# A gated-scan and ternary block: weights scaled by a bound on their rows, B before A, and the preparation laid over more beats

## The chip, the cores and the metric

The kernel runs on one core of a Trainium2 chip. The core has five engines with a queue of instructions each, which meet only through semaphores: TensorE (PE in the profile), VectorE (DVE), ScalarE (ACT), GpSimd (POOL) and SyncE (SP), which here issues all DMA transfers. The metric is the time of one execution on the device in microseconds (us).

## The reference, cut to what matters

The input x has 2 sequences of 8192 rows of 512 numbers. Two blocks follow each other, each added to its input:

```
n = layernorm(x)                         # plain, without weight
xn = layernorm(n) * ln_w + ln_b
alpha = sigmoid(xn @ Wa.T + ba)          # gate, 512 states
u     = xn @ WB.T + bB
h[t]  = alpha[t] * h[t-1] + u[t]         # scan along the rows
y     = h @ WC.T + bC + D * n
x1    = x + layernorm(y)

z  = layernorm(x1)
xh = z @ Hadamard(512)
xq = round(xh / step) * step             # 4 bits, step from the row's largest value
wq = ternary(FW) * scale                 # scale from the row's mean magnitude
out = x1 + layernorm(xq @ wq.T)
```

All weights are 512 x 512, and all of them are prepared inside the kernel: scaled into a good range for 16-bit numbers, transposed, and split into a high and a low 16-bit part (the main products are sums of three f16 products).

## The kernel before

The 16384 rows are 128 tiles of 128 rows; four tiles of one sequence and then four of the other make a group of `G = 4` each. The whole kernel is a software pipeline of 144 beats (`beats`), written out in full: in beat s, each engine works on several tiles at once, the normalization of tile s-1, the projections of step s-5, the scan of s-6, the state projection of s-9, and so on to the store of s-16. Each engine's instructions stand in the order of its own `beat` function; there is no scheduler.

A step t of the scan is one block of 128 states over the four tiles of a group. PE first projects it (`project`): 12 products for U into the PSUM bank UU (L538), then 12 for the gate into AL (L538). ACT evicts UU with a scale and a bias (L745) and AL through the sigmoid (L756), DVE runs the scan (L379), ACT and POOL split the result into a high and a low f16 part (L715, L840). There is one bank UU, so PE's U of step t waits until the scan of step t-1 has read it (`wait(pe, scan_done, k0 + t5)`). After four steps, `project_states` (L551, L556) makes the tile's y in a bank YY.

A tile comes in by way of DVE statistics (L426, L435), POOL's power -0.5 (L856), DVE's `nb_x` (L367), the normalization n on ACT (L729) with its high part (L740), POOL's low part (L848) and a DMA transpose on SP (L923). POOL's product with D, `dx` (L837), holds the buffer of n, which has two places.

**The preparation** stands at the end of the beats 0 to 10 (`prepare(s)` of each engine) in the same queues. POOL multiplies each row of Wa and then of WB by ln_w (`products`, L781); DVE takes each row's largest magnitude (L218) and a scale from it (L223 to L227); ACT scales the rows (L608); PE transposes them with an identity (L497); ACT takes the high part out of PSUM (L641), DVE the low part (L247). In beat 3, POOL multiplies both matrices by ln_b (L787, eight instructions), ACT and DVE sum the rows (L618, L240), ACT also sums squares for the rows' norms, and the norms and biases give a bound `sig` on the states (L253 to L263). In beat 4, WC is transposed, scaled by `sig` (L650), and the largest value of all partitions is found: `wc_scale` takes it per partition (L269, L271) and waits for POOL's `partition_all_reduce` (L797, `common_top`). Beat 5 makes WC's high and low parts (L656, L287), beat 6 the bias row bC in three bf16 parts (L295 to L303, eight DVE instructions of 512 columns) and the first ternary row block; the other three (L317, L318) stand in beats 7 and 8. PE turns them in beats 9 and 10.

Of the kernel before, what the change touches and what calls it, by code (L numbers as in the profile page):

```python
# [29 lines left out]
P = 128  # L30
# [11 lines left out]
LAST = 16  # L42
ROUND_BEATS = 16


def gated_scan_ternary_block(nc, x, Wa, ba, WB, bB, WC, bC, D, lw, lb, FW, ident, signs, out):
# [11 lines left out]
    with ExitStack() as ctx:  # L58
# [6 lines left out]
        def sem(name):  # L65
# [32 lines left out]
        ones16 = sb("ones16", [P, P], BF16)  # L98
# [33 lines left out]
        cols = sb("cols", [P, 24, C])  # L132
        (ba_c, bB_c, baw, bBw, bap, bBp, rmA, rmB, wiA, wiB, saA, saB, ssq, nrm, ab, sig, isig,
         su, bu, asum, sc, hp, hn, swc) = [cols[:, n, :] for n in range(24)]
        one = sb("one", [P, 8])
        top, gtop, ginv, Gp, btop, iGp, EGp = [one[:, n:n + 1] for n in range(7)]
        b_left, b_part = ob[:, 3, :], ob[:, 2, :]
        b_half = sb("b_half", [P, DM], BF16)
# [4 lines left out]

        def turned(n):

            return (FF0, FF1, XH, TB)[n % 4] if n < 3 * C else (FF0, FF1)[n % 2]
# [10 lines left out]
        (lw_loaded, ident_loaded, row_loaded, d_loaded, wc_loaded, fw_loaded, memset_done, prep_v, wl_done, w_scaled,  # L157
         w_turned, w_hi, w_lo, wlb_done, sums_done, norms_done, top_done, wc_hi, bnx_done, aggx_done, tx_done,
# [5 lines left out]
            "lw_loaded", "ident_loaded", "row_loaded", "d_loaded", "wc_loaded", "fw_loaded", "memset_done", "prep_v",  # L164
            "wl_done", "w_scaled", "w_turned", "w_hi", "w_lo", "wlb_done", "sums_done", "norms_done", "top_done",
            "wc_hi", "bnx_done", "aggx_done", "tx_done", "pows_done", "nbx_done", "er_done", "gr_done",
# [6 lines left out]
        def wait(eng, s, count):  # L173

            if not isinstance(count, int) or count > 0:
                eng.wait_ge(s, count)

        def live(k0, tile):

            return not isinstance(k0, int) or 0 <= k0 + tile < TILES  # L180

        def first(k0):

            return isinstance(k0, int) and k0 == 0
# [14 lines left out]
        BIAS_SUMS, SQUARES, MAGNITUDES = C, 2 * C, 3 * C  # L199
# [4 lines left out]
        def _(dve):  # L204
            dve.wait_ge(memset_done, 6)
# [8 lines left out]
            def top_of_rows(first, W_l, rm, blocks):  # L214

                for j in blocks:
                    dve.wait_ge(wl_done, first + j + 1)
                    step(nc.vector.tensor_reduce(rm[:, j:j + 1], W_l[:, j, :], AX_X, ALU.max,  # L218
                                                 apply_absolute_value=True))
# [9 lines left out]
            def whole_bias_A():  # L229

                dve.wait_ge(row_loaded, 3 * 16)
# [4 lines left out]
            def whole_bias_B():  # L236

                for j in range(C):
                    dve.wait_ge(wlb_done, C + j + 1)
                    step(nc.vector.tensor_reduce(bBw[:, j:j + 1], WB_raw[:, j, :], AX_X, ALU.add))  # L240
                step(nc.vector.tensor_tensor(bBp, bBw, bB_c, ALU.add))

            def low_parts(first, WT):

                for j in range(C):
                    dve.wait_ge(w_hi, first + j + 1)
                    nc.vector.tensor_tensor(WT[:, 1, :, j * P:(j + 1) * P],  # L247
                                            turned(first + j)[:, :].rearrange("p (c n) -> p c n", c=C),
                                            WT[:, 0, :, j * P:(j + 1) * P], ALU.subtract).then_inc(w_lo, 1)

            def state_scales():
# [14 lines left out]
            def wc_scale():  # L266
# [7 lines left out]
                ready["top"] = count[0]  # L274
                dve.wait_ge(top_done, 1)
                step(nc.vector.tensor_scalar(gtop, gtop, TOP_FLOOR, None, ALU.max))
                step(nc.vector.reciprocal(ginv, gtop))
                step(nc.vector.tensor_scalar(ginv, ginv, W_TOP, None, ALU.mult))
                step(nc.vector.tensor_scalar(Gp, gtop, 1.0 / W_TOP, None, ALU.mult))
                step(nc.vector.reciprocal(iGp, Gp))  # L280
                step(nc.vector.tensor_scalar(EGp, iGp, iGp, EPS, ALU.mult, ALU.mult))
                ready["ginv"] = count[0]
# [76 lines left out]
            def beat(k0, s):  # L359
# [110 lines left out]
                if first(k0):  # L470
                    prepare(s)
# [484 lines left out]
```

## Time and profile before

| | |
|---|---|
| median of 3 runs | 1321.85 us (1321.46 to 1323.83) |
| the profiled execution | 1322.95 us |
| its span in the trace | 1320.6 us |
| PE busy | 1222.9 us (93%) |
| DVE busy | 1199.3 us (91%) |
| POOL busy | 1044.5 us (79%) |
| ACT busy | 1020.3 us (77%) |
| PE in 40 slices of 33 us (busy tenths) | 2259999999999999999999999999999999999963 |

The span is the time from the first to the last instruction on the core; what lies around it, 2.35 us, is the start and the end of the execution. A slice of 9 means that the engine was busy for 90% or more of it. A busy PE is not yet PE at its peak, since matmuls overlap; its granted clock is told apart from it (1.00 is 2.4 GHz, 0.50 is 1.2 GHz).

### The profile page before, as it was taken

What the parts mean: (1) busy time and instruction counts of PE and PEld (TensorE: products, weight loads), DVE (VectorE), ACT (ScalarE), POOL (GpSimd) and SP (SyncE); (2) the same over time, 40 slices, a digit from 0 to 9 for tenths busy, and PEclk for the clock granted to TensorE, in tenths of its full rate; (3) what the DMA queues carried; (4) which work ended last, traced back from release to release, by engine and by line L of the source; (5) the groups of instructions that cost most, each with busy time, mean ns of one, the idle gap of its engine ahead of it and who ended that gap; (6) DMA issues with size and microseconds to landing.
All of it is one profiled execution on the core that took longest, in us unless ns stands there. A gap on an engine that the chain in (4) does not pass through costs nothing.

```text
span 1320.6 us, 22594 instructions
## 1 busy us (share of the span) xinstructions
PE 1222.9 (93%) x6344; PEld 586.7 (44%) x6344; DVE 1199.3 (91%) x3273; ACT 1020.3 (77%) x1715; POOL 1044.5 (79%) x1198
## 2 busy tenths in 40 slices
PE   2259999999999999999999999999999999999963
PEld 2124444444444444444444444444444444444421
DVE  4475899999999999999999999999999999999886
ACT  4445788888888888888888888888888888888763
POOL 5556888888888888888888888888888888888652
PEclk9979999999999999999999999999999999999986
DMA  7012465665656566666566565656556565655233
GB/s 239 18 33 57 100 138 121 134 123 130 133 123 132 121 136 121 136 122 131 128 127 133 120 135 120 138 121 132 127 126 135 121 133 120 138 121 118 72 80 88
DMA packets 381085, 157.84 MB, mean 120 GB/s; under 512 B 345504, under 2 KB 345632, under 8 KB 380960
## 3 DMA queue, kind: packets, MB, share of 16 engines
q1 hardware_dynamic: 380960, 156.41, 54.7%
q8 instruction: 50, 0.82, 0.3%
q14 instruction: 75, 0.61, 0.2%
HBM read 38.90 MB, written 33.55 MB: 55 GB/s over the span
## 4 chain that ended last, share of the span: by engine, by line
PE 89%; DVE 3%; POOL 3%; issue 2%; DMA 1%; ACT 1%; POOLq 0%; SPq 0%; DVEq 0%; ACTq 0%
PE YY L556 25%; PE UU L538 25%; PE AL L538 25%; PE FF L568 8%; PE XH L592 4%; PE YY L551 2%; POOL xt L781 1%; POOL hf L787 1%; DMA zT<-z 1%; POOL rs L856 1%; DVE hf L379 0%; DMA hf<-in_L_attn_W_alpha_w_dram 0%; ACT n L729 0%; POOL n L848 0%; POOL dx L837 0%
## 5 line engine op out<-in xcount | busy, mean ns | idle before, releaser
L538 PE MATMUL UU<-nT,WBT 128*128 128x512 f16 x1536 | 360.5, 385 | 40.9 <-issue 22.3
L556 PE MATMUL YY<-WCT,hT 128*128 128x512 f16 x1536 | 356.5, 382 | 0.0
L538 PE MATMUL AL<-nT,WaT 128*128 128x512 f16 x1536 | 352.8, 379 | 0.0
L538 PEld LDWEIGHTS UU<-nT,WBT 128*128 128x128 f16 x1536 | 151.7, 99 | 228.0 <-issue 32.1
L837 POOL TENSOR_TENSOR dx<-n,Dbc 128x512 f32<-128x512 f32 x128 | 164.4, 1285 | 98.7 <-DVE YY L397 91.1
L538 PEld LDWEIGHTS AL<-nT,WaT 128*128 128x128 f16 x1536 | 150.5, 98 | 182.3 <-issue 2.1
L556 PEld LDWEIGHTS YY<-WCT,hT 128*128 128x128 f16 x1536 | 151.3, 99 | 169.4 <-issue 5.0
L856 POOL TENSOR_TENSOR rs<-ve,pw 128x4 f32<-128x4 f32 x142 | 144.5, 1018 | 63.0 <-DVE ve L461 59.6
L749 ACT ACTIVATE xt<-xt,t_y 128x512 f32<-128x512 f32 x128 | 92.4, 722 | 99.2 <-DVE t_y L453 99.1
L840 POOL TENSOR_TENSOR hT<-hf,hT 128x512 f16<-128x512 f32 x128 | 148.2, 1158 | 19.9 <-ACT hT L715 19.9
L848 POOL TENSOR_TENSOR n<-n 128x512 f16<-128x512 f32 x128 | 147.9, 1155 | 15.4 <-ACT n L740 15.4
L379 DVE TENSOR_TENSOR_SCAN hf<-al,hf,UU 128x512 f32<-128x512 f32 x120 | 152.6, 1271 | 0.0
L756 ACT ACTIVATE al<-AL,cols 128x512 f32<-128x512 f32 x128 | 99.5, 777 | 53.6 <-PE AL L538 53.6
L568 PE MATMUL FF<-ternT,qT 128*128 128x512 f16 x512 | 133.9, 385 | 7.2 <-DMA qT<-q 7.2
L825 POOL TENSOR_TENSOR w<-xt 128x256 f32<-128x256 f32 x128 | 92.9, 726 | 39.7 <-DVE xt L468 39.7
L720 ACT ACTIVATE ob<-xt,t_f 128x512 f32<-128x512 f32 x128 | 92.4, 722 | 33.5 <-DVE t_f L391 33.2
L724 ACT ACTIVATE qm<-XH,qi 128x512 f32<-128x512 f32 x128 | 87.9, 687 | 36.9 <-DVE qi L405 36.9
L413 DVE SCALAR_TENSOR_TENSOR FF<-FF,qs,swbc 128x512 f32<-128x512 f32 x128 | 97.1, 758 | 17.1 <-PE FF L568 3.8
L729 ACT ACTIVATE n<-xt,nb_x,rs 128x512 f32<-128x512 f32 x128 | 102.7, 802 | 12.7 <-DVE nb_x L367 12.7
L745 ACT ACTIVATE UU<-UU,cols 128x512 f32<-128x512 f32 x128 | 95.9, 750 | 14.1 <-PE UU L538 14.1
L397 DVE SCALAR_TENSOR_TENSOR YY<-YY,gr,dx 128x512 f32<-128x512 f32 x128 | 97.1, 759 | 4.9 <-PE YY L556 4.3
L832 POOL TENSOR_TENSOR WC_raw<-w 128x256 f32<-128x256 f32 x128 | 92.8, 725 | 10.0
(137 smaller groups left out, 2156.6 us busy)
## 6 DMA issues: line engine op xcount, KB each, us to landing
xt<-in_L_attn_x_dram SPq DMA_DIRECT2D x128, 256.0 KB, 3.2
out_dram<-ob SPq DMA_DIRECT2D x128, 256.0 KB, 3.3
nT<-n SPq DMA_TRANSPOSE x128, 3.1
zT<-z SPq DMA_TRANSPOSE x128, 3.0
qT<-q SPq DMA_TRANSPOSE x128, 2.4
hf<-in_L_attn_W_alpha_w_dram SPq DMA_DIRECT2D x4, 256.0 KB, 4.7
hf<-in_L_attn_W_B_w_dram SPq DMA_DIRECT2D x4, 256.0 KB, 7.2
WC_raw<-in_L_attn_W_C_w_dram SPq DMA_DIRECT2D x1, 1024.0 KB, 8.1
```

Of the source, the lines that this page charges most:

```text
L379: nc.vector.tensor_tensor_scan(hf[:, (t6 // G) % 2, t6 % G, :], al[:, t6 % 2, :], UU[:, :], start, ALU.mult, ALU.add).then_inc(scan_done, 1)
L397: nc.vector.scalar_tensor_tensor(out=YY[t10 % 2][:, :], in0=YY[t10 % 2][:, :], scalar=gr[:, t10 % SS, :], in1=dx[:, t10 % DXS, :], op0=ALU ...
L413: nc.vector.scalar_tensor_tensor(out=FF[t14 % 2][:, :], in0=FF[t14 % 2][:, :], scalar=qs[:, t14 % SS, :], in1=swbc[:, :], op0=ALU.mult, op ...
L538: last = nc.tensor.matmul(bk[:, :], WT[:, wh, c, (a % G) * P:(a % G + 1) * P], nT[:, i_par, nh, c, :], start=p == 0 and c == 0, stop=p == ...
L556: last = nc.tensor.matmul(YY[n % 2][:, :], hT[:, par, hh, c, i * P:(i + 1) * P], WCT[:, wh, c, :], start=False, stop=c == C - 1 and hh == 1)
L568: last = nc.tensor.matmul(FF[t14 % 2][:, :], qT[:, t14 % 2, c * P:(c + 1) * P], ternT[:, c, :], start=c == 0, stop=c == C - 1)
L729: nc.scalar.activation(n1[:, t1 % 2, :], xt[:, t1 % XS, :], ACT.Identity, bias=nb_x[:, t1 % SS, :], scale=rs[:, t1 % SS, 0:1]).then_inc(n1 ...
L756: nc.scalar.activation(al[:, t5 % 2, :], AL[:, :], ACT.Sigmoid, bias=bap[:, t5 % G:t5 % G + 1], scale=saA[:, t5 % G:t5 % G + 1]).then_inc( ...
L837: nc.gpsimd.tensor_tensor(dx[:, t2 % DXS, :], n1[:, t2 % 2, :], Dbc[:, :], ALU.mult).then_inc(dx_done, 1)
L840: nc.gpsimd.tensor_tensor(hT[:, (t6 // G) % 2, 1, t6 % G, :], hf[:, (t6 // G) % 2, t6 % G, :], hT[:, (t6 // G) % 2, 0, t6 % G, :], ALU.sub ...
L848: nc.gpsimd.tensor_tensor(n16[:, t1 % 2, 1, :], n1[:, t1 % 2, :], n16[:, t1 % 2, 0, :], ALU.subtract).then_inc(lo1_done, 1)
L856: nc.gpsimd.tensor_tensor(rs[:, s % SS, :], ve[:, s % SS, :], pw[:, 0:4], ALU.pow).then_inc(pows_done, 1)
```

## The change

- **Scales from a bound.** A row's largest magnitude is taken from the raw weight and multiplied by the largest magnitude of ln_w (`lmx`): a bound on the scaled row instead of its own maximum. POOL's eight products with ln_w go. ln_w itself is applied when a turned block leaves PSUM: then its index lies along the partitions, and it is the scale of ACT's eviction (`high_parts`) and the scalar of DVE's low part. For that a column form `lwc` of ln_w is loaded, the 12th transfer of SP's queue, on the same semaphore as the row form.
- **A bound without norms.** `sig` comes from the same bound times 512; ACT's sums of squares and POOL's power of them go.
- **B first.** WB is loaded, scaled and turned ahead of Wa. The turns of Wa go into other banks (UU, AL, YY0, YY1), and all 16 transposes of a matrix stand by row block.
- **More beats.** A's maxima stand in beats 2 and 3, its scaling and turning, all bias sums and the state scales in beat 4, WC's turns in 5, its maximum and POOL's all-reduce in 6, the scales in 7, WC's low part and the bias row in 8, the ternary blocks in 9 to 11, their turns in 11 and 12, the row of scales in 13.
- **Two banks for U at the start.** Steps 1 and 3 use YY1 (`state_bank`), so the first four U wait for the scan one step further back.
- **The bias row** is cast on ACT into one tile whose rows 0, 32 and 64 a matrix `pick` selects; two DVE subtractions of 64 and 32 partitions stand between the casts. The diagonal of scales moves from DVE to ACT.
- POOL's powers and low parts stand first in the beats 0 to 4; the loads of tiles 8 to 11 are issued together in beat 5.

The rest of the diff renames (a running offset `k0`, always 0, is taken out).

```diff
+        def state_bank(t):
+            return YY1 if t < G and t % 2 else UU
...
+            def top_of_lw():
+                dve.wait_ge(lw_loaded, 2 * 16)
+                step(nc.vector.tensor_reduce(lmx, lwb, AX_X, ALU.max, apply_absolute_value=True))
...
-                step(nc.vector.tensor_scalar(rm, rm, TINY, None, ALU.max))
+                step(nc.vector.tensor_scalar(rm, rm, lmx, TINY, ALU.mult, ALU.max))
...
+                for c in range(C):
+                    dve.wait_ge(w_hi, first + c + 1)
+                    nc.vector.scalar_tensor_tensor(out=WT[:, 1, c, :], in0=turned(first + c)[:, :], scalar=lwc[:, c:c + 1],
+                                                   in1=WT[:, 0, c, :], op0=ALU.mult, op1=ALU.subtract).then_inc(w_lo, 1)
...
-                dve.wait_ge(norms_done, 1)
-                step(nc.vector.tensor_tensor(nrm, nrm, rmB, ALU.mult))
-                step(nc.vector.scalar_tensor_tensor(out=sig, in0=nrm, scalar=SQ * 1.001, in1=ab,
+                step(nc.vector.scalar_tensor_tensor(out=sig, in0=rmB, scalar=DM * 1.001, in1=ab,
...
+            def bias_left(k):
+                b = P >> k
+                dve.wait_ge(bias_cast, k)
+                step(nc.vector.tensor_tensor(bCb[:b, :], bCb[:b, :], bC16[:b, :], ALU.subtract))
...
+                elif s == 6:
+                    wc_top()
+                elif s == 7:
+                    wc_scale()
+                elif s == 8:
+                    wc_low()
+                    bias_left(1)
+                    bias_left(2)
+                elif s == 9:
+                    tern_scales()
+                    tern(0)
+                elif s == 10:
+                    tern(1)
+                    tern(2)
+                elif s == 11:
+                    tern(3)
...
-                    wait(pe, scan_done, k0 + t5)
+                    wait(pe, scan_done, t5 - 1 if t5 < G else t5)
...
-                    project(UU, WBT, t5, (t5 // G) % 2, U_done)
+                    project(state_bank(t5), WBT, t5, (t5 // G) % 2, U_done)
...
                 if s == 0:
-                    products(wa_loaded, Wa_raw, Wa_l)
+                    bias_products(wb_loaded, WB_raw, WB_b)
                     pool.wait_ge(d_loaded, 16)
-                elif s == 1:
-                    products(wb_loaded, WB_raw, WB_l)
-                elif s == 3:
-                    bias_products(Wa_raw, 0, C)
-                    bias_products(WB_raw, 0, C)
-                    norms()
                 elif s == 4:
+                    bias_products(wa_loaded, Wa_raw, Wa_b)
+                elif s == 6:
                     common_top()
```

On POOL, the place of the all-reduce (the second ISA row; the ISA rows before and after it have no operand and load the code of the instruction that follows) in the kernel before, from the last products of the preparation on (`n` is a tile's low part, `rs` its powers, `hT` a scan's low part):

```order
L787 TENSOR_TENSOR hf<-hf,ob 128x512 x3
L792 TENSOR_TENSOR cols<-cols,pw 128x4 [waits sums_done]
L837 TENSOR_TENSOR dx<-n,Dbc 128x512 [waits n1_done]
L848 TENSOR_TENSOR n<-n 128x512 [waits n_turned1,hi1_done]
L856 TENSOR_TENSOR rs<-ve,pw 128x4 [waits tx_done]
L797 ISA
L797 ISA one<-one 128x1 [waits prep_v]
L837 ISA
L837 TENSOR_TENSOR dx<-n,Dbc 128x512 [waits n1_done]
L848 TENSOR_TENSOR n<-n 128x512 [waits n_turned0,hi1_done]
L856 TENSOR_TENSOR rs<-ve,pw 128x4 [waits tx_done]
```

and in the changed kernel:

```order
L871 TENSOR_TENSOR dx<-n,Dbc 128x512 [waits prep_v,n1_done]
L874 TENSOR_TENSOR hT<-hf,hT 128x512 [waits hhi_done]
L846 TENSOR_TENSOR n<-n 128x512 [waits n_turned1,hi1_done]
L838 TENSOR_TENSOR rs<-ve,pw 128x4 [waits tx_done]
L811 ISA
L811 ISA one<-one 128x1 [waits prep_v]
L871 ISA
L871 TENSOR_TENSOR dx<-n,Dbc 128x512 [waits n1_done]
L874 TENSOR_TENSOR hT<-hf,hT 128x512 [waits hhi_done]
L846 TENSOR_TENSOR n<-n 128x512 [waits n_turned0,hi1_done]
L838 TENSOR_TENSOR rs<-ve,pw 128x4 [waits tx_done]
```

The all-reduce stands two beats later: before, no scan's low part (`hT`) stands ahead of it, now one does, and the power that follows it is that of tile 7 instead of tile 5.

On PE, from the turns of WC to the first state projection, before (U goes to UU, the gate to AL):

```order
L497 MATMUL TB<-I128,WC_raw 128x128 x4
L538 MATMUL UU<-nT,WBT 128x512 x12
L538 MATMUL AL<-nT,WaT 128x512 x12
L538 MATMUL UU<-nT,WBT 128x512 x12
L538 MATMUL AL<-nT,WaT 128x512 x12
```

and in the changed kernel:

```order
L548 MATMUL UU<-nT,WBT 128x512 x12
L548 MATMUL AL<-nT,WaT 128x512 x12
L510 MATMUL FF0<-I128,WC_raw 128x128 x4
L510 MATMUL FF1<-I128,WC_raw 128x128 x4
L510 MATMUL XH<-I128,WC_raw 128x128 x4
L510 MATMUL TB<-I128,WC_raw 128x128 x4
L548 MATMUL YY1<-nT,WBT 128x512 x12
L548 MATMUL AL<-nT,WaT 128x512 x12
```

WC's turns now follow the first step's two projections, and the second step's U goes to YY1. In both kernels five such pairs come before the first state projection into YY0.

## Rows read from the trace of the kernel before

**Rows 1.** Busy time by stretch: from:to, then each engine, PEclk, DMA share, GB/s.

```profile
600.00:700.00 100.00, 100.00 (x531) 48.00 (x529) 97.02 (x271) 82.93 (x140) 84.13 (x97) 1.00 0.62 130
```

**Rows 2.** The chain that ended last, in order of time: start, us, what.

```profile
105.31 2.76 PE UU L538 x12
```

**Rows 3.** Timeline, POOL: start, us, engine, line, out<-in, count, [idle before <-releaser].

```profile
52.59 1.15 POOL L848 TENSOR_TENSOR n<-n 128x512 f16<-128x512 f32 x1 [2.86 <-ACT n L740]
53.70 1.00 POOL L856 TENSOR_TENSOR rs<-ve,pw 128x4 f32<-128x4 f32 x1
60.45 0.38 POOL L797 PARTITION_ALL_REDUCE one<-one  x1 [5.75 <-issue]
68.39 2.99 POOL L837 TENSOR_TENSOR dx<-n,Dbc 128x512 f32<-128x512 f32 x1 [7.56 <-issue]
...
72.45 1.06 POOL L856 TENSOR_TENSOR rs<-ve,pw 128x4 f32<-128x4 f32 x1
73.50 1.25 POOL L837 TENSOR_TENSOR dx<-n,Dbc 128x512 f32<-128x512 f32 x1
```

**Rows 4.** Timeline, DVE, from the all-reduce's inputs to the bias row.

```profile
57.17 0.69 DVE L271 TENSOR_REDUCE one<-bCb 128x1 f32<-128x512 f32 x1
...
67.90 2.35 DVE L287 SCALAR_TENSOR_TENSOR WCT<-xt,one,WCT 128x2048 f16<-128x2048 f32 x1 [4.47 <-ACT WCT L656]
...
73.62 0.21 DVE L367 TENSOR_SCALAR nb_x<-mv_x,rs 128x1 f32<-128x1 f32 x1 [3.36 <-POOL rs L856]
73.75 1.21 DVE L379 TENSOR_TENSOR_SCAN hf<-al,UU 128x512 f32<-128x512 f32 x1
...
75.92 1.21 DVE L295 TENSOR_SCALAR ob<-bCb,one 128x512 f32<-128x512 f32 x1
```

**Rows 5.** Timeline, PE, projections after the stall and the first state projection.

```profile
62.02 3.14 PE L538 MATMUL AL<-nT,WaT 128*128 128x512 f16 x12
75.02 5.14 PE L538 MATMUL UU<-nT,WBT 128*128 128x512 f16 x12 [9.85 <-DVE hf L379]
...
110.72 2.75 PE L556 MATMUL YY<-WCT,hT 128*128 128x512 f16 x12
```

**Rows 6.** DMA issues of the first 40 us: queue, count, KB each, median us to landing.

```profile
nT<-n SPq DMA_TRANSPOSE x3, 3.1
...
cols<-in_L_attn_W_alpha_b_dram SPq DMA_DIRECT2D x1, 2.0 KB, 6.0
cols<-in_L_attn_W_B_b_dram SPq DMA_DIRECT2D x1, 2.0 KB, 6.9
```

**Rows 7.** Timeline, SP: the issue of the tenth transfer.

```profile
5.45 0.45 SPq L884 DMA_DIRECT2D cols<-in_L_attn_W_alpha_b_dram  x1
```

**Rows 8.** Timeline, ACT: scaling of rows, a tile's n and high part, scaled evictions.

```profile
12.50 2.56 ACT L608 ACTIVATE xt<-xt,cols 128x512 f32<-128x512 f32 x4 [10.50 <-DVE cols L225]
14.97 0.80 ACT L729 ACTIVATE n<-xt,nb_x,rs 128x512 f32<-128x512 f32 x1
15.79 0.63 ACT L740 ACTIVATE n<-n 128x512 f16<-128x512 f32 x1
...
52.41 1.25 ACT L650 ACTIVATE xt<-FF,cols 128x512 f32<-128x512 f32 x2
```

**Rows 9.** Busy time by stretch, 75 to 77 us, columns as in the first group.

```profile
75.00:77.00 2.00, 1.98 (x5) 0.74 (x6) 1.93 (x5) 1.96 (x3) 1.15 (x1) 0.50 0.06 13
```

**Rows 10.** Timeline, DVE: ternary row blocks, POOL idle and busy; a later row's end.

```profile
84.31 0.49 DVE L317 TENSOR_SCALAR ob<-FW_raw,cols 128x512 f32<-128x512 f32 x1
84.83 0.75 DVE L318 SCALAR_TENSOR_TENSOR FW_raw<-FW_raw,cols,ob 128x512 f32<-128x512 f32 x1
...
87.93 1.21 DVE L317 TENSOR_SCALAR ob<-FW_raw,cols 128x512 f32<-128x512 f32 x1
89.17 1.59 DVE L318 SCALAR_TENSOR_TENSOR FW_raw<-FW_raw,cols,ob 128x512 f32<-128x512 f32 x1
...
118.40 0.75 DVE L468 SCALAR_TENSOR_TENSOR xt<-YY,rs_y,xt 128x512 f32<-128x512 f32 x1 [0.79 <-ACT xt L749]
```

More of the change, by code:

```diff
@@ L42 @@
 LAST = 16
+MEMSETS = 6
 ROUND_BEATS = 16
@@ L173, in wait, with live, rows @@
         def wait(eng, s, count):
-            if not isinstance(count, int) or count > 0:
+            if count > 0:
                 eng.wait_ge(s, count)
[L178 to L184, printed above, removed]
+        def live(tile):
+            return 0 <= tile < TILES
         def beats(eng, beat, last=LAST):
             for s in range(TILES + last):
-                beat(0, s)
-        def rows(k0, n):
+                beat(s)
+        def rows(n):
             half = n // (2 * G)
-            return (n // G) % 2, k0 * (P // 2) + half * GT + (n % G) * P
+            return (n // G) % 2, half * GT + (n % G) * P
         block = ctx.enter_context(nc.Block())
-        BIAS_SUMS, SQUARES, MAGNITUDES = C, 2 * C, 3 * C
+        BIAS_SUMS, MAGNITUDES = C, 2 * C
         ready = {}
@@ L622, in bias_sums, with high_parts @@
-            def bias_sums():
-                act.wait_ge(wlb_done, C)
-                row_sums(ACT.Copy, Wa_raw, baw, range(C))
-            def squares():
-                act.wait_ge(w_scaled, 2 * C)
-                row_sums(ACT.Square, WB_l, ssq, range(C), 1.0 / W_TOP)
-            def magnitudes(*blocks):
+            def high_parts(first, WT):
+                act.wait_ge(lw_loaded, 2 * 16)
+                for c in range(C):
+                    act.wait_ge(w_turned, first + c + 1)
+                    nc.scalar.activation(WT[:, 0, c, :], turned(first + c)[:, :], ACT.Copy,
+                                         scale=lwc[:, c:c + 1]).then_inc(w_hi, 1)
@@ L634, in magnitudes @@
+            def bias_sums():
+                for j in range(C):
+                    act.wait_ge(wlb_done, C + j + 1)
+                    if j:
+                        act.wait_ge(sums_done, j)
+                    nc.scalar.activation(al[:, 1, :], Wa_b[j], ACT.Copy, accum_out=baw[:, j:j + 1]).then_inc(sums_done, 1)
+            def magnitudes():
                 act.wait_ge(fw_loaded, 2 * 16)
-                row_sums(ACT.Abs, FW_raw, asum, blocks)
-            def high_parts(first, WT):
+                act.wait_ge(w_lo, 2 * C)
@@ L639, in high_parts @@
                 for j in range(C):
[L640 to L643 removed]
+                    act.wait_ge(sums_done, C + j)
+                    nc.scalar.activation(YY0[:, :], FW_raw[:, j, :], ACT.Abs, accum_out=asum[:, j:j + 1]).then_inc(sums_done, 1)
@@ L657, in wc_high, with bias_first, bias_rest, diagonal @@
                                      WC_s.rearrange("p c d -> p (c d)"), ACT.Copy, scale=ginv).then_inc(wc_hi, 1)
+            def bias_first():
+                nc.scalar.activation(bCb[:, :], bCb[:, :], ACT.Copy, scale=ginv).then_inc(bias_scaled, 1)
+                act.wait_ge(bias_scaled, 1)
+                nc.scalar.activation(bC16[:, :], bCb[:, :], ACT.Copy).then_inc(bias_cast, 1)
+            def bias_rest():
+                for k in (1, 2):
+                    b = P >> k
+                    act.wait_ge(prep_v, ready["left", k])
+                    nc.scalar.activation(bC16[:b, :], bCb[:b, :], ACT.Copy).then_inc(bias_cast, 1)
+            def diagonal():
+                act.wait_ge(prep_v, ready["swc"])
+                for j in range(C):
+                    nc.scalar.activation(swbc[:, j * P:(j + 1) * P], I128[:, :], ACT.Copy,
+                                         scale=swc[:, j:j + 1]).then_inc(diag_done, 1)
             def tern_out(a, b):
@@ L864, in _, with load @@
         def _(sp):
-            def load(k0, n):
-                b, t0 = rows(k0, n)
-                wait(sp, final_done, k0 + n - XS + 1)
+            def load(n):
+                b, t0 = rows(n)
+                wait(sp, final_done, n - XS + 1)
                 sp.dma_start(xt[:, n % XS, :], x[b, bass.ds(t0, P), :]).then_inc(x_loaded[n % XS], 16)
```

647 lines of the change are left out of this document (316 added, 331 removed).

## The prediction, made before the run

> **What bounds the kernel now.** I read the page's slices first: PE is at 9 in all slices but the first three and the last two. The busy time by stretch says the same of the middle: from 600 to 700 us PE is busy for all 100, DVE for 97.0 [rows 1]. In that loop the change alters no instruction and no wait (from the 16th beat on the order is the same), nor in the tail. So only the start can move the time, and the question is when PE becomes full. The chain of waits, read in order of time, answers it: it leaves PE for the last time at length before the U of step 4, which starts at 105.31 [rows 2]; from there to the tail it is almost all PE, apart from 0.75 us at the turn of the scales, which both kernels have. The sum below is therefore the new start of U(4), plus what PE then loses until its queue is full.
>
> The timelines show what holds U(4) at 105.31. POOL's power of tile 4 ends at 54.70. Then POOL does nothing useful until 60.45, does the all-reduce in 0.38, and again nothing until 68.39 [rows 3]: before and after this one instruction it spends 5.75 and 7.56 us for which the trace names no releaser, and the order of instructions has a code load (ISA) at both places. The power of tile 5 ends only at 73.51, and DVE, whose first instruction of beat 6 needs it, starts at 73.62 with `nb_x` and then the first scan [rows 3, 4]. So at 73.5 not one scan is done, and four scans stand between there and U(4), each taking turns with a U and a gate of PE and with DVE's preparation (the bias row alone begins with 1.21 us and has eight such instructions [rows 4]). That takes 105.31 - 73.51 = 31.8 us.
>
> **The change part by part.** I follow the changed order with durations of the rows; from here on all times after "new" are worked out.
>
> *To the all-reduce.* POOL's products with ln_w no longer stand ahead of the maxima, but DVE's first step now waits for both forms of ln_w. The column form is transfer 12. The tenth is issued at 5.45, 0.45 each [rows 7], so it is issued at about 6.0 less what a shorter queue saves, say 5.8; the two such columns of before landed 6.0 and 6.9 after issue [rows 6]: 11.8 to 12.7, and I take 12.0, since the 6.0 was that of the first. Then five reductions at 0.69 and three column steps at 0.21 [rows 4], 4.1: new 16.1. ACT scales B, 2.56, then tile 0's n and high part, 0.80 + 0.63 [rows 8]: 20.1. Four high parts of B at 0.62 (1.25 for two scaled evictions [rows 8]), then tile 1's n: 24.0. From here a loop is closed, because n has two places and `dx` frees one: POOL's low part 1.15 and `dx` 1.25 [rows 3], ACT's 1.43, three times with the last `dx` left out: 24.0 + 2.40 + 1.43 + 2.40 + 1.43 + 1.15 = 32.8, and the transpose lands 3.1 later [rows 6]: U(0) starts at 35.9. A's scaling, turns and parts stand beside this on ACT and PE (2.56 + 2.5 after 31.7, so 36.8) and are needed by the gate, not by U(0). U(0) 5.14 and the gate 3.14 [rows 5]: 44.2. WC's four scaled evictions follow the gate's sigmoid (as long as one, 0.62): 47.3. Then on ACT a scan's high part 0.63 and tile 5's n, 1.43; on POOL its low part 1.15 and the power 1.00: 51.5. A hand-over costs up to 0.11 (73.51 to 73.62 [rows 3, 4]), and there are about a dozen; with 0.5 for them, POOL meets the all-reduce at **52.0** instead of 54.70. Its input (a reduction of four blocks, at about 2.35 like the other instruction of that size [rows 4], and small steps) is ready at about 51, so it does not wait for that. The small additions here (three memsets of one row, the scalar operand of the low parts, transposes by row block) lie beside these waits; between nothing and one such DVE instruction, 0.7 us each, they cost nothing unless DVE becomes late, and DVE waits for POOL's power at each of these beats.
>
> *The stall itself* stays: 5.75 + 0.38 + 7.56 [rows 3]. After it come `dx`, one scan's low part, tile 6's low part and the power of tile 7. The `dx` of before took 2.99 [rows 3], but it ran beside DVE's WC low part from 67.90 to 70.25 [rows 4] and ended 1.13 after it; DVE is idle there now, so I take the 1.25 of the next one. New: 52.0 + 13.7 + 1.25 + 1.15 + 1.15 + 1.00 = 70.3 against 73.5. The Trainium skill (GPSIMD Engine Reference, Architecture) gives 5.95 us for the first call of freshly loaded code, with no instruction shown for it; by it both loads would be 11.9 instead of 13.3, and U(4) 1.4 earlier. The rows show one load each way, so I keep 13.3.
>
> *After the stall* is where the time comes from. U and gate of the steps 0 to 3 no longer need the scans in between, so PE has done all four pairs by about 63 while POOL was stalled, and scans 0 and 1 are done too. Left are scan(2) and scan(3). DVE: `nb_x` 0.21 and scan 1.21 [rows 4], 71.8; the statistics of tile 8 (0.96, from 74.96 to 75.92 [rows 4]), 72.8. WC's low part, 2.35, meets POOL's: ACT's high part of scan 2 (0.63) and POOL's low part (1.15) end at 73.6, so 73.6 to 76.0; then POOL's low part of tile 7 to 77.1 and its transpose to 80.2. DVE's first subtraction (0.69, as a reduction of as many columns), ACT's cast 0.63, the second subtraction 0.69: 79.1; `nb_x` and scan(3): 80.6. U(4) needs both tile 7's transpose and scan(3): **80.7**. If DVE and POOL did not exclude each other there, it would be 1.9 less, 78.8: 72.8 + 2.35 + 0.69 + 0.63 + 0.69 + 0.21 + 1.21 = 78.6 and a hand-over. The Trainium skill (SBUF — State Buffer, SBUF: two separate sides) lets a DVE instruction with two SBUF inputs and a GpSimd one that reads SBUF run only one after the other; the 2.99 of `dx` is what the rows have for it, and 80.7 goes by that.
>
> So U(4) starts 105.3 - 80.7 = 24.6 us sooner: 2.7 before the stall, 0.5 in it, 21.4 after it.
>
> *What is given back.* PE idles from 63 to 80.7. After an idle of 9.85 a U took 5.14, at a granted clock of 0.50 (1.2 GHz) [rows 5, 9]; before, U(4) takes 2.76 [rows 2]: 2.4. Then the ternary blocks: two of them now stand in DVE's beat 10, between the finished YY(0) and scan(5). YY(0) ends at 80.7 + 5.1 + 2.7 + 2.8 = 91.2 and PE wants U(6) after U(5), gate and YY(1), 8.0 later (2.6 to 2.75 each [rows 5]), at 99.2. DVE finishes tile 0's x1 5.7 after YY(0) (from 113.47 to 119.15 [rows 5, 10]), at 96.9. A ternary block took 1.24 with POOL idle and 2.80 with POOL busy [rows 10]; one of each, then 1.4 for `nb_x` and the scan: 102.4. PE waits 3.2 (1.6 to 4.7 by the two ends). One more wait I see, the first XH for its transpose behind ACT's ternary evictions: 0.8.
>
> **The sum**: 24.6 - 2.4 - 3.2 - 0.8 = 18.2. The profiled execution took 1322.95 (span 1320.6 and 2.35 around it); it lay 1.1 above the median of the runs. New: 1304.7 in that execution's terms, **1303.7** as a median.
>
> **Rivals.** (1) *More is given back*: DVE's ternary blocks are all slow, and PE, stopping for over 2 us in several beats, runs each first U at the lower clock. 4.7 for U(6), 2.4 twice more, 2 for U(7) and XH: 2.4 + 4.7 + 4.8 + 2 = 13.9, a gain of 10.7, 1311. For it speaks that DVE's 2.80 came whenever POOL was busy [rows 10]; against, that DVE has less to do in these beats than in the loop.
> (2) *Less is given back*: DVE and POOL pass each other and the ternary blocks are quick: U(4) at 78.8, waits 1.6 and none for XH: 26.5 - 2.4 - 1.6 = 22.5, 1299.
> (3) *The change doesn't do what it says*: the wait for the column of ln_w holds B back so long that the steps 2 and 3 fall behind the stall again. It would have to land 18 us later, near 30; the two such columns landed within 6.9 [rows 6]. No change, 1322.
> (4) *Slower*: the loop. DVE is idle for 3.0 of 100 us there [rows 1], with PE's 49 matmuls a beat and 531 seen about 9.2 us a beat, so 0.28 a beat. The start sets anew at which point of a beat POOL's and DVE's instructions meet. If one DVE instruction more per beat is held as the ternary ones are (1.59 instead of 0.75 [rows 10]), DVE needs 0.56 a beat more than PE: over 115 beats 64 us, less 18: 1368. It decides from 0.28 + 18.2 / 115 = 0.44 us a beat on. Against it: a late DVE makes PE late, which moves the meeting point back, and nothing in the loop's order changed.
>
> **How the numbers follow.** Forecast 0.60 (1299 to 1309), (1) 0.19, (2) 0.13, (3) 0.03, (4) 0.05. The range leaves out (3), (4) and the far ends of (1) and (2): 1296 to 1314. Less than 0.2% (2.6 us) can't be told from no change: faster 0.92, same 0.03, slower 0.05.
>
> **What would show it.** In the changed profile: lw's reduction at 12; U(0) near 36; POOL's idle stretches around the all-reduce from 52 to 66; PE's first eight projections done by 64 and then idle; U(4) near 81 and at the lower clock; a PE wait of 2 to 5 us ahead of U(6); the loop unchanged. I am wrong if U(4) starts after 90, if the loads are not twice there, or if PE waits in the loop.

## The result and the profile after

The changed kernel takes 1303.41 us (median of 4 runs, 1302.03 to 1305.01) against 1321.65 (4 runs, 1321.38 to 1323.83): ratio 0.9859, 95% interval 0.9842 to 0.9876. The forecast was 1303.7, in a range of 1296 to 1314. Its profiled execution took 1303.0, with a span of 1300.9.

The stretch that answers to [rows 1] (stretch, its length, busy time of PE, PEld, DVE, ACT and POOL, granted clock, DMA share, GB/s) shows the same loop:

```profile
600.00:700.00 100.00, 99.68 (x524) 48.06 (x529) 97.09 (x271) 82.92 (x140) 84.12 (x97) 1.00 0.62 130
```

A beat lasts 9.296 us in both, and the last U starts at 1247.13 before and at 1228.91 after, 18.2 apart. At U(9), the first one behind all preparation, they stand 150.22 to 131.91, 18.3 apart: the gain is made before that and kept. The spans differ by 1.5 more; that is in the tail of these two executions (73.5 us from the last U on, and 72.0) and not in the medians, which differ by 18.24.

The steps of POOL in the changed kernel, against [rows 3] (start, length, engine, line, what it writes from what, idle time ahead and its releaser):

```profile
50.73 1.01 POOL L838 TENSOR_TENSOR rs<-ve,pw 128x4 f32<-128x4 f32 x1
57.42 0.38 POOL L811 PARTITION_ALL_REDUCE one<-one  x1 [5.68 <-issue]
64.68 1.25 POOL L871 TENSOR_TENSOR dx<-n,Dbc 128x512 f32<-128x512 f32 x1 [6.88 <-issue]
...
68.12 1.05 POOL L838 TENSOR_TENSOR rs<-ve,pw 128x4 f32<-128x4 f32 x1
...
72.73 2.94 POOL L846 TENSOR_TENSOR n<-n 128x512 f16<-128x512 f32 x1 [0.21 <-ACT n L765]
```

DVE in the changed kernel, against [rows 4, 10]: the first reduction, what follows the stall, and the two ternary blocks of beat 10:

```profile
11.84 0.69 DVE L222 TENSOR_REDUCE one<-ob 128x1 f32<-128x512 f32 x1 [7.08 <-DMA cols<-in_L_attn_ln_w_dram]
...
69.28 0.21 DVE L379 TENSOR_SCALAR nb_x<-mv_x,rs 128x1 f32<-128x1 f32 x1 [10.28 <-POOL rs L838]
...
71.59 3.07 DVE L304 SCALAR_TENSOR_TENSOR WCT<-xt,one,WCT 128x2048 f16<-128x2048 f32 x1
...
77.83 1.21 DVE L391 TENSOR_TENSOR_SCAN hf<-al,YY 128x512 f32<-128x512 f32 x1
...
94.44 0.48 DVE L328 TENSOR_SCALAR ob<-FW_raw,cols 128x512 f32<-128x512 f32 x1
94.95 1.10 DVE L329 SCALAR_TENSOR_TENSOR FW_raw<-FW_raw,cols,ob 128x512 f32<-128x512 f32 x1
...
96.08 0.83 DVE L328 TENSOR_SCALAR ob<-FW_raw,cols 128x512 f32<-128x512 f32 x1
```

PE in the changed kernel, against [rows 2, 5]: U of the steps 0, 3, 4 and 6, then the three small waits that follow:

```profile
37.06 4.88 PE L548 MATMUL UU<-nT,WBT 128*128 128x512 f16 x12 [1.14 <-DVE WaT L246]
...
56.47 2.75 PE L548 MATMUL YY<-nT,WBT 128*128 128x512 f16 x12
...
79.09 4.36 PE L548 MATMUL UU<-nT,WBT 128*128 128x512 f16 x12 [17.28 <-DVE hf L391]
...
99.48 4.41 PE L548 MATMUL UU<-nT,WBT 128*128 128x512 f16 x12 [2.64 <-DVE hf L391]
...
115.89 0.62 PE L603 MATMUL XH<-S,zT 128*128 128x128 f16 x8 [0.56 <-DMA zT<-z]
...
120.87 2.75 PE L548 MATMUL UU<-nT,WBT 128*128 128x512 f16 x12 [0.67 <-DMA nT<-n]
...
131.04 1.04 PE L579 MATMUL FF<-ternT,qT 128*128 128x512 f16 x4 [0.69 <-ACT swbc L690]
```

This is the forecast's picture: two idle stretches of POOL around the all-reduce, all U of the steps 0 to 3 done before the second of them ends, U(4) released by scan(3), and a wait ahead of U(6). U(4) starts 105.31 - 79.09 = 26.2 sooner. What is given back is read from U(4) to U(9), of before and then of the changed kernel, columns as in the first fence:

```profile
105.31:150.22 44.91, 44.57 (x229) 22.11 (x230) 28.07 (x75) 30.29 (x51) 34.44 (x39) 1.00 0.36 74
```
```profile
79.09:131.91 52.82, 48.04 (x225) 22.74 (x230) 34.89 (x85) 29.78 (x52) 36.01 (x39) 0.94 0.26 58
```

52.82 - 44.91 = 7.9: PE is busy 3.5 longer for the same work, at a lower clock, and idle 4.4 longer. 26.2 - 7.9 = 18.3.

### The profile page after: what moved, and what is told of

It reads as the page before. It is cut to its first block, busy times and chain, and to the rows that moved or that the text cites. A ratio compares the mean times of both kernels' runs of the same rounds, so it can differ in the third digit from the quotient of the medians.

```text
span 1300.9 us, 22509 instructions
## 1 busy us (share of the span) xinstructions
PE 1212.8 (93%) x6278; PEld 583.8 (45%) x6344; DVE 1191.8 (92%) x3266; ACT 1020.9 (78%) x1715; POOL 1034.6 (80%) x1189
## 4 chain that ended last, share of the span: by engine, by line
PE 88%; DVE 3%; issue 3%; ACT 2%; POOL 2%; DMA 2%; SPq 0%; POOLq 0%; ACTq 0%; DVEq 0%
PE YY L567 25%; PE UU L548 25%; PE AL L548 24%; PE FF L579 8%; PE XH L603 4%; PE YY L562 1%; POOL rs L838 1%; DMA zT<-z 0%; DMA qT<-q 0%; POOL dx L871 0%; DMA cols<-in_L_attn_ln_w_dram 0%; POOL n L846 0%; DVE YY L409 0%; ACT n L754 0%; DVE hf L391 0%
## 5 line engine op out<-in xcount | busy, mean ns | idle before, releaser
L548 PE MATMUL UU<-nT,WBT 128*128 128x512 f16 x1512 | 352.3, 383 | 21.7 <-DVE hf L391 19.9
L548 PEld LDWEIGHTS UU<-nT,WBT 128*128 128x128 f16 x1512 | 148.8, 99 | 204.8 <-DVE hf L391 22.2
L480 DVE SCALAR_TENSOR_TENSOR xt<-YY,rs_y,xt 128x512 f32<-128x512 f32 x128 | 96.1, 751 | 6.2 <-ACT xt L774 4.8
```

The source lines that it names most:

```text
L480: nc.vector.scalar_tensor_tensor(out=xt[:, t10 % XS, :], in0=YY[t10 % 2][:, :], scalar=rs_y[:, t10 % SS, :], in1=xt[:, t10 % XS, :], op0=A ...
L548: last = nc.tensor.matmul(bk[:, :], WT[:, wh, c, (a % G) * P:(a % G + 1) * P], nT[:, i_par, nh, c, :], start=p == 0 and c == 0, stop=p == ...
```

## The experiments

What remained open was not whether, but why: the forecast laid 21.4 us on what follows the stall, and could not say how much of that is the second bank, the later place of the all-reduce, or the lighter preparation. All ratios are to the kernel before, run beside the kernel; "to the changed one" is the difference of the ratios times 1322 us. Their intervals are about 0.0015 to each side, 2 us; a difference of two such ratios is uncertain by some 3 us, so that A, B, F and I can't be told from the changed kernel by their time alone. U(4) and U(9) are their starts in the one profiled execution of each kernel.

| kernel | U(4) | U(9) | ratio, 95% interval | to the changed one |
|---|---|---|---|---|
| changed | 79.09 | 131.91 | 0.9859, 0.9842 to 0.9876 | |
| A one bank | 81.32 | 134.21 | 0.9864, 0.9848 to 0.9879 | +0.7 |
| B all-reduce two beats earlier | 80.21 | 132.91 | 0.9869, 0.9852 to 0.9885 | +1.3 |
| C both | 87.40 | 141.51 | 0.9925, 0.9913 to 0.9938 | +8.7 |
| D both, bias row on DVE | 89.54 | 142.47 | 0.9928, 0.9915 to 0.9940 | +9.1 |
| E before, with two banks | 100.84 | 148.61 | 0.9965, 0.9952 to 0.9979 | +14.0 |
| F ln_w's column by itself | 78.84 | 131.53 | 0.9866, 0.9849 to 0.9882 | +0.9 |
| G F and later loads | 76.08 | 128.44 | 0.9828, 0.9814 to 0.9841 | -4.1 |
| H ternary blocks in the stall | 79.14 | 128.41 | 0.9834, 0.9819 to 0.9849 | -3.3 |
| I WC's low part in the stall | 76.84 | 129.89 | 0.9842, 0.9826 to 0.9858 | -2.2 |
| J no all-reduce | 71.71 | 125.64 | 0.9800, 0.9786 to 0.9815 | -7.8 |
| K J, G, blocks in beat 9 | 66.30 | 114.85 | 0.9734, 0.9721 to 0.9747 | -16.5 |
| L K, WC's parts later | 64.74 | 116.26 | 0.9737, 0.9722 to 0.9753 | -16.1 |

**A: one bank for U.**

```diff
-            return YY1 if t < G and t % 2 else UU
+            return UU
...
-                    wait(pe, scan_done, t5 - 1 if t5 < G else t5)
+                    wait(pe, scan_done, t5)
```

> The changed kernel, but every U goes to one PSUM bank and waits for the scan before it, as in the kernel before; all else as changed. Theory A (the gain after the stall comes from scans 0 and 1 standing ahead of the late all-reduce, with the second bank only letting U(3) pass): scans 0 and 1 still end by 54, so U(2) is late by 2.3 at most; U(3) waits for scan(2) at 70.6, takes 4.9 at the lower clock, gate to 78, scan(3) at 81, U(4) at 81 to 82 but at the full clock: 0 to 2 us slower than the changed kernel, 1303.5 to 1305.5. Rival B (the second bank is what brings the gain, since before each scan, U and gate took turns): U(4) after 88, 9 us slower or more, 1312 or above.

PE of this kernel, U of steps 2 to 4:

```profile
54.53 2.76 PE L548 MATMUL UU<-nT,WBT 128*128 128x512 f16 x12 [2.19 <-DVE hf L391]
...
70.48 4.71 PE L548 MATMUL UU<-nT,WBT 128*128 128x512 f16 x12 [10.59 <-DVE hf L391]
...
81.32 4.41 PE L548 MATMUL UU<-nT,WBT 128*128 128x512 f16 x12 [3.55 <-DVE hf L391]
```

As theory A had it: U(2) waits only for scan(1), U(3) for scan(2) behind the stall. U(4) is 2.2 later and U(9) 2.3; in time that is +0.7, within the intervals. The expectation that U(4) would then run at the full clock failed (4.41).

**B: the all-reduce two beats earlier.** The turns of WC, its scaled evictions, the maxima and the all-reduce move to beat 4 on their engines.

```diff
+                    wc_top()          (end of DVE's beat 4)
...
-                elif s == 6:
-                    wc_top()
...
-                elif s == 6:
-                    common_top()
+                    common_top()      (end of POOL's beat 4; PE's turns and ACT's state_scaled() likewise, from 5 to 4)
```

> The changed kernel, but WC's turns and scaled evictions, the maxima and the all-reduce stand two beats earlier, at the place that they had in the kernel before; both banks stay. POOL then waits for the maxima at about 46.5, and its stall ends near 59.5. Theory A (the place of the all-reduce is what brings the gain): all four scans stand behind the stall again, 8 us each as before: U(4) at about 91, 10 to 12 us slower than the changed kernel, 1314. Rival B (the banks bring it): with U and gate not waiting for scans, four scans behind the stall go at POOL's pace of 4.7 a beat: scan(0) at 63, scan(3) at 77 to 79, U(4) at 79 to 82: within 3 us of the changed kernel, 1301 to 1306.

POOL of this kernel:

```profile
47.12 0.38 POOL L808 PARTITION_ALL_REDUCE one<-one  x1 [7.88 <-DVE one L287]
54.49 1.25 POOL L867 TENSOR_TENSOR dx<-n,Dbc 128x512 f32<-128x512 f32 x1 [6.99 <-issue]
```

Rival B was right: four scans behind the stall, and U(4) still at 80.21. The row also shows why the stall is shorter there: POOL came at 39.2, waited 7.88 for the maxima, which DVE had ready at 46.98, and did the all-reduce 0.14 later. The 5.7 that POOL spends ahead of it in the changed kernel, where the input is ready before POOL is, lay under that wait.

**C: both.**

> Both edits at once: one bank for U, and the all-reduce two beats earlier. Theory A: about as the earlier all-reduce alone (1314 if that is right). Rival B: about as the one bank alone. A third view (A and B are one: either the bank or the late all-reduce frees U and gate from the scans, and only without both do the four steps run one after the other): scan(0) at 63, then 8 to 9 us a step: U(4) at 88 to 92, 10 to 13 us slower than the changed kernel, while each edit alone costs under 3.

PE of this kernel, U of steps 1 to 4:

```profile
58.84 4.54 PE L546 MATMUL UU<-nT,WBT 128*128 128x512 f16 x12 [16.36 <-DVE hf L390]
...
68.16 4.24 PE L546 MATMUL UU<-nT,WBT 128*128 128x512 f16 x12 [2.19 <-DVE hf L390]
...
77.40 2.76 PE L546 MATMUL UU<-nT,WBT 128*128 128x512 f16 x12 [2.19 <-DVE hf L390]
...
87.40 5.30 PE L546 MATMUL UU<-nT,WBT 128*128 128x512 f16 x12 [4.65 <-DVE hf L390]
```

The third view was right: now every U waits for the scan before it, 9 to 10 us a step. Each edit alone costs about 1, which can't be told from nothing, both 8.7. Bank and place are two ways to the same thing, and neither is worth anything that these runs could see as long as the other is there.

**D: the bias row back on DVE as well.**

```diff
-                    bias_left(1)
-                    bias_left(2)
+                    bias_rows()       (the eight instructions of the kernel before; ACT's casts go; the rest of the edit is left out)
```

> One bank, the earlier all-reduce, and the row of the bias made by eight DVE instructions as in the kernel before instead of by ACT and two subtractions. If the three account for the 21 us after the stall, with the lighter start for the rest, U(4) comes at 93 to 97 and the time is 14 to 18 us above the changed kernel, 1317 to 1321. If the eight instructions lie beside waits of DVE: within 1 us of the kernel with the first two alone.

POOL, DVE and PE of this kernel:

```profile
46.71 0.38 POOL L817 PARTITION_ALL_REDUCE one<-one  x1 [7.79 <-DVE one L289]
```
```profile
57.63 1.21 DVE L403 TENSOR_TENSOR_SCAN hf<-al,UU 128x512 f32<-128x512 f32 x1
```
```profile
89.54 4.44 PE L559 MATMUL UU<-nT,WBT 128*128 128x512 f16 x12 [6.88 <-DVE hf L403]
```

The first branch missed. The second was met in time, +0.4 to C and within the intervals, but not by its reason: the eight instructions do not lie beside waits, since U(4) is 2.1 later. U(4) and the gate behind it take 1.2 less than in C (YY(0) starts 7.1 after U(4) and not 8.3; U(4) itself takes 4.44 and not 5.30), so that 1.0 is left at U(9).

**E: the second bank in the kernel before**, with `state_bank` and the earlier wait put in there (the scan and ACT's eviction take the bank from it too; left out below).

```diff
-                    project(UU, WBT, t5, (t5 // G) % 2, U_done)
+                    project(state_bank(t5), WBT, t5, (t5 // G) % 2, U_done)
...
-                    wait(pe, scan_done, k0 + t5)
+                    wait(pe, scan_done, t5 - 1 if t5 < G else t5)
```

> The kernel before with the second bank for U alone (steps 1 and 3 into YY1, each U waiting for the scan before the last). Theory (in the kernel before the four steps are held by DVE's own preparation: from 73.62 to U(4) DVE waits only 1.59 us ahead of scan(2) and 2.65 ahead of scan(3), the rest is the bias row, the ternary blocks, the diagonal): U(4) at most 4.2 us sooner, at 101, and 3 to 4 us gained, 0.997 of the kernel before. Rival (the bank is worth here what it was worth in the changed kernel with the earlier all-reduce, 7.5 us): 0.994 or less.

DVE of this kernel, the four scans:

```profile
73.72 1.21 DVE L383 TENSOR_TENSOR_SCAN hf<-al,UU 128x512 f32<-128x512 f32 x1
...
85.72 1.21 DVE L383 TENSOR_TENSOR_SCAN hf<-al,YY 128x512 f32<-128x512 f32 x1
...
93.09 1.21 DVE L383 TENSOR_TENSOR_SCAN hf<-al,UU 128x512 f32<-128x512 f32 x1
...
99.58 1.21 DVE L383 TENSOR_TENSOR_SCAN hf<-al,YY 128x512 f32<-128x512 f32 x1
```

No scan waits any more, and still scan(3) comes at 99.58: from 73.6 on DVE works through its own preparation. U(4) is at 100.84 (101 expected), 4.5 sooner. The gain over the runs is 4.6 us (2.8 to 6.3). The trace does not tie these two numbers together: in this execution, the slowest of the five, U(4) runs at the lower clock (5.30), and at U(9) only 1.6 is left; where the other runs win the rest is not shown. In the kernel before it was thus DVE, not PE's waits, that filled most of the 31.8 us from the stall to U(4). One wait stays in the code here, as in the changed kernel: U(4) waits for scan(3), though with two banks scan(2) is the last to read its own. What that costs was not tried.

**F and G: an earlier start.** F gives ln_w's column its own semaphore; G also issues WC, the bias row and tile 5 behind the transpose of tile 1, the rest of the loads behind that of tile 3.

```diff
-                dve.wait_ge(lw_loaded, 2 * 16)
+                dve.wait_ge(lw_loaded, 16)
...
-                act.wait_ge(lw_loaded, 2 * 16)
+                act.wait_ge(lwc_loaded, 16)
...
+                if s == 2:                                        (G, in SP's beat, behind the transpose of n)
+                    sp.dma_start(WC_raw[:, :, :], ...)
+                    sp.dma_start(bCb[:, :], row(bC))
+                    load(5)
+                if s == 4:
+                    load(6), load(7), FW_raw, S128     (shortened; all of these go from the head of the queue)
```

> The changed kernel, but the column of ln_w has a semaphore of its own, so that DVE's first reduction waits only for the row of ln_w and the evictions alone wait for the column. Theory: the first reduction at 5.5 instead of 11.84, POOL's next bound is the landing of D at 15, so the low part of tile 0 ends at 17.3 instead of 20.9; U(0) at 33.5, the stall and U(4) 3.6 sooner: 1300. Rival (A's loads or the transposes set U(0)): under 1 us, 1303.

> The kernel in which the column of ln_w has its own semaphore (no gain by itself: the first reduction came 6.3 us sooner, U(0) only 0.2), and in which SP issues WC, the row of the bias and tile 5 behind the transpose of tile 1, and tiles 6 and 7, the ternary weights and the signs behind that of tile 3. Theory: there ACT waited 5.02 us for the first transpose, issued at 17.25 behind 4 MB of loads; without them ahead it lands some 3 us after issue, n(2) and n(3) follow at 4 us each, U(0) at 32, and the stall and U(4) come 4.5 to 5 us sooner than in the changed kernel: 1299. Rival (the landing of the later loads holds WC's turns, the magnitudes or a tile's statistics instead): under 2 us gained, 1302 or more.

DVE's first reduction and ACT's high part of tile 2 in F:

```profile
5.71 0.69 DVE L222 TENSOR_REDUCE one<-ob 128x1 f32<-128x512 f32 x1 [1.01 <-DMA ob<-in_L_attn_ln_w_dram]
```
```profile
26.74 0.63 ACT L765 ACTIVATE n<-n 128x512 f16<-128x512 f32 x1 [5.02 <-DMA nT<-n]
```

The first step was 6.1 sooner, U(0) 0.2: F's theory missed. ACT may not overwrite tile 0's n before its transpose has read it, and that transpose, issued at 17.25 behind the loads, ended at 26.7. G, with these loads behind it, has U(0) at 33.16, 3.9 sooner, and POOL done ahead of the stall at 47.96 instead of 51.74, 3.8 sooner; 0.7 of that went into a longer stall (5.98 and 7.33 around the all-reduce). So the rival of F (the transfers) was the cause, and the start is bound by two chains of nearly one length.

**H and I: DVE's preparation into the stall.** H moves the ternary scales and blocks from beats 9 to 11 to the end of beat 7; I moves WC's low part and the two subtractions of the bias there.

```diff
                 elif s == 7:                            (the lines that go from the later beats are left out)
                     wc_scale()
+                    tern_scales()                       (H)
+                    for j in range(C):
+                        tern(j)
+                    wc_low()                            (I, with ACT's bias_rest() behind bias_first())
+                    bias_left(1)
+                    bias_left(2)
```

> The changed kernel, but the scales and all four ternary blocks stand in DVE's beat 7, right behind the scale of WC, where DVE is idle for 10 us while POOL is stalled. Theory (the wait of 2.64 ahead of U(6) and its 1.66 at the lower clock come from the two blocks in beat 10): U(6) waits under 0.6 and takes 2.75, 3.5 to 4.3 us gained: 1299.5. Rival (another of beat 10's instructions comes as late, or the wait comes back at U(7) or U(8)): 0 to 1.5 us gained, 1302.5.

> The changed kernel, but WC's low part and the two subtractions of the bias (with ACT's casts between them) stand in beat 7, in DVE's idle time under the stall, instead of in beat 8. Theory (beside WC's low part POOL's low part of tile 7 took 2.94 instead of 1.15, and both hold scan(3)): that low part ends at 73.8, its transpose lands at 76.9, U(4) at 77.0 instead of 79.1: 2.1 us gained, 1301.3. Rival (the transpose of tile 7 alone sets U(4), or what is gained is waited for at U(6)): none, 1303.4.

PE of H, U of step 6; then POOL's low part of tile 7 and U(4) in I:

```profile
97.63 2.75 PE L545 MATMUL UU<-nT,WBT 128*128 128x512 f16 x12
```
```profile
72.45 1.15 POOL L844 TENSOR_TENSOR n<-n 128x512 f16<-128x512 f32 x1 [0.21 <-ACT n L763]
```
```profile
76.84 4.54 PE L547 MATMUL UU<-nT,WBT 128*128 128x512 f16 x12 [17.02 <-DMA nT<-n]
```

Both theories held in the traces: U(6) waits for nothing and runs at the full clock (3.3 gained, 3.5 at U(9)), and without WC's low part beside it POOL's instruction takes 1.15 again, U(4) comes at 76.84 (77.0 expected) and now waits for tile 7's transpose (2.0 at U(9); the 2.2 in time is less than its uncertainty).

**J: no all-reduce.** DVE spreads each partition's maximum over a row of 128, PE transposes the tile, DVE takes the maximum of each row.

```diff
-                pool.partition_all_reduce(gtop, top, P, RMAX).then_inc(top_done, 1)
...
+                step(nc.vector.tensor_scalar(tops[:, :], ones[:, :], top, None, ALU.mult))
...
+                    nc.tensor.transpose(XH[:, 0:P], tops[:, :], I128[:, :]).then_inc(top_done, 1)
...
+                step(nc.vector.tensor_reduce(gtop, XH[:, 0:P], AX_X, ALU.max))
```

> The changed kernel without the all-reduce on POOL: DVE spreads the maxima over a 128x128 tile, PE transposes it into a free bank, and DVE takes the maximum of each row, which is the maximum over the partitions. Theory (POOL's 13 us around the all-reduce hold U(4)): no stall, powers of tile 7 at about 59, scan(2) at 60, WC's low part beside POOL's low part of tile 7 to 65, U(4) at 70: 8 to 9 us gained, 1294.5. Rival (with the stall gone, ACT and DVE need the time for what stood beside it: WC's high part, the bias, the magnitudes): U(4) at 76 or later, under 3 us gained, 1300.5 or more.

PE of this kernel, U of step 4:

```profile
71.71 5.28 PE L554 MATMUL UU<-nT,WBT 128*128 128x512 f16 x12 [6.07 <-DMA nT<-n]
```

7.8 of the expected 8 to 9 were gained (6.3 at U(9)). Of 12.9 us of stall 7.4 reach U(4), where tile 7's transpose is next; U(4) still runs at the lower clock (5.28).

**K and L: the gains together.** K joins J, G and all four ternary blocks in beat 9; L also puts WC's high part behind the sigmoid of step 3 and its low part in beat 9.

```diff
                 elif s == 9:
+                    wc_low()                            (L, from beat 8)
                     tern_scales()
-                    tern(0)
+                    for j in range(C):
+                        tern(j)
...
-                    wc_high()                           (L: from ACT's beat 7 to the end of beat 8)
```

> The maxima by PE's transpose instead of the all-reduce, the earlier ln_w with the later loads, and all four ternary blocks in DVE's beat 9, where DVE idled 4.25 us ahead of scan(4) in the kernel with PE's transpose. If the three gains add (8.5, 4.5 and 3.5 us): U(4) at 67, no wait over 0.6 ahead of U(6), 1287. If the earlier start is waited for at the sigmoid of step 2 or the ternary blocks delay scan(4): 1291 or more.

> The same, with WC's high part (2.0 on ACT) behind the sigmoid of step 3 and WC's low part in DVE's beat 9, so that neither stands ahead of tile 7's n, its low part and scan(3). Theory (in the kernel with PE's transpose, ACT reached scan 2's high part 1.7 late behind WC's high part, and POOL's low part of tile 7 ran 0.4 long beside DVE): U(4) 2 to 2.6 us sooner than without the shift, 1284.5. Rival (YY(0) now waits for WC's low part, or the ternary blocks behind it hold scan(4)): no gain or up to 2 us slower, 1287 to 1289.

U(4) and U(5) of K, then of L:

```profile
66.30 4.36 PE L550 MATMUL UU<-nT,WBT 128*128 128x512 f16 x12 [6.11 <-DMA nT<-n]
...
76.06 2.76 PE L550 MATMUL UU<-nT,WBT 128*128 128x512 f16 x12
```
```profile
64.74 4.96 PE L550 MATMUL UU<-nT,WBT 128*128 128x512 f16 x12 [4.59 <-DVE hf L390]
...
77.47 2.76 PE L550 MATMUL UU<-nT,WBT 128*128 128x512 f16 x12 [2.37 <-DVE hf L390]
```

In K the three gains add within the noise: 7.8 + 4.1 + 3.3 = 15.2 against 16.5 measured; its 1288.45 us (1286.86 to 1289.53) are less than either kernel's. For L the rival of its expectation was right: U(4) is 1.6 sooner, but scan(4) is now late behind WC's low part and the blocks, PE waits 2.37 ahead of U(5), and U(9) is 1.4 later than in K; in time the two can't be told apart.

## Why the prediction was right

**Up to the stall.** The first reduction came at 11.84 (12.0), the scales were ready at 15.91 (16.1), POOL ended its last power at 51.74 (52.0). U(0) at 37.06 was 1.2 late, and for a reason that I had laid beside the path: it waits for the first low part of Wa, since Wa's first turn stands in U's bank. The chain that ended last, in order of time (start, us, what), does go through U(0), as the forecast had it, and through Wa's high and low part, which it had laid beside:

```profile
35.37 0.70 ACT WaT L626
36.16 0.76 DVE WaT L246
...
37.06 4.88 PE UU L548 x12
41.94 2.60 PE AL L548 x12
44.56 0.45 ACT al L781
...
50.77 0.94 POOL rs L838
```

The 1.2 did no harm because the rest was shorter than I had it: from U(0) to the end of the power it took 14.7 and not 16.1 (U(0) and the gate 7.5 instead of 8.3, and the 0.5 for hand-overs was hardly needed). So 52.0 was met within 0.3 by two errors of opposite sign too.

**The stall** cost 5.68 + 0.38 + 6.88 = 12.9 where 13.7 was taken over from [rows 3]; the way back was 0.7 shorter. Over all kernels with the all-reduce in its new place the first part took 5.65 to 5.98 and the second 6.88 to 7.33. The 5.95 that the Trainium skill (GPSIMD Engine Reference, Architecture) gives for a first call is met by the first within 0.3 and not by the second.

**After it.** The power of tile 7 ended at 69.17 (70.3), U(4) started at 79.09 (80.7). That DVE and POOL exclude each other there, as I had chosen, was right, and only the start was earlier: WC's low part took 3.07 from 71.59, beside POOL's low part of scan 2 up to 72.5, and POOL's low part of tile 7 took 2.94 up to 75.67; alone they take 2.35 and 1.15 (I). 72.5 + 2.35 + 1.15 = 76.0: they went nearly one after the other, as the Trainium skill says of a DVE instruction with two SBUF inputs and a GpSimd one that reads SBUF (SBUF — State Buffer, SBUF: two separate sides).

**Given back** were 7.9 instead of 6.4, and this is the term that was mis-sized. U(4) at the lower clock cost 1.6 (2.4), the wait ahead of U(6) 2.64 (3.2), XH's 0.56 (0.8). Not in the sum were U(6)'s own 4.41 instead of 2.75 behind that wait, 1.66, and the wait of 0.67 for tile 8's transpose; FF(0)'s 0.69 answers to 0.34 at the row's turn before. That makes 7.5; the last 0.4 was not followed. The forecast had the lower clock on U(6) only in its first rival. U(4)'s 1.6 sooner and these 1.5 cancel: that the median was met to 0.3 us is luck, two errors of opposite sign.

**The reading that failed** is the split "2.7 before the stall + 0.5 in it + 21.4 after". It is right as an account of where the clock stands at three points, and wrong as an account of what earned it. Against the kernel before, D (one bank, the old place of the all-reduce, the old bias row) is 9.5 us faster (7.9 to 11.2): this is what the rest of the change brings without them, the lighter preparation, WB's earlier turn and the other moves together; they were not tried apart. It brings it ahead of the first scan: that one comes at 57.63 instead of 73.75 [rows 4], 16.1 sooner, and from there to U(4) D takes 31.9 where the kernel before took 31.6; between U(4) and U(9) 8.0 are given back. With the all-reduce in the same place it runs at 46.7 instead of 60.45 [rows 3], 13.7 sooner, where my sum credits 2.7, because it compares with an all-reduce that stands two beats later. The bank or the later place bring some 8 us more, either of them alone and hardly more together; for the bias row 0.4 was measured, which can't be told from nothing.

**The rivals.** Less given back (1299) and more (1311) both had a part: U(4) came between 78.8 and 80.7, and a first U behind a wait did run at the lower clock once more, not twice. The column of ln_w was on time; the loop did not change.

## What to carry to other kernels

A path of waits tells where the time stands, not what a part of a change is worth: where two parts of a change remove the same wait, undoing either one costs next to nothing, and only undoing both shows what they are worth. Ahead of a stall that can't be avoided, look at what the other engines do in it: here DVE idled for 10 us under the stall and then made PE wait with work that could have stood there. And a stop of PE can cost more than the wait: behind every stop of 2.6 us and more in these traces, the U that followed took 4.05 to 5.30 us instead of 2.75.

## What the runs showed of the hardware

The granted clock of the changed kernel in the first 2 us of U(4) and of U(6), behind 17.28 and 2.64 us of idle time, and of C in U(3), behind 2.19:

```profile
79.10:81.00 1.90, 1.90 (x5) 0.72 (x6) 1.83 (x7) 1.87 (x3) 1.15 (x1) 0.50 0.00 0
...
99.50:101.50 2.00, 2.00 (x5) 0.71 (x6) 1.93 (x6) 1.92 (x3) 1.29 (x2) 0.50 0.00 0
```
```profile
77.40:79.40 2.00, 2.00 (x10) 0.94 (x11) 1.93 (x5) 1.97 (x4) 0.00 (x0) 1.00 0.00 0
```

0.50 is 1.2 GHz, 1.00 is 2.4 GHz. A stop of 2.19 us left U(3) of C at the full clock (2.76), and U(2) of the same kernel, behind as long a stop 9 us earlier, took 4.24, its clock falling while it ran (0.80 from 68.2 to 70, 0.50 from 70.5 to 72). U(5) of L, behind 2.37, took 2.76. So the length of such a stop alone does not set it. What does was not tried.

The idle time ahead of the all-reduce need not be paid: in B, C and D POOL came 7.8 to 7.9 us ahead of the instruction and waited for its input, and it ran 0.14 us after that was ready. The idle time behind it, 6.84 to 7.61, was there in every kernel with the instruction, and J, without it, shows neither. Whether POOL could be made to take the second one earlier too was not tried; J goes round it.
